# Grams with 53 or 58 stationary columns for a pair, and whole banks moved for three tiles

### What is the reference?

```python
e = jnp.stack([tbl_0[ids[:, 0]], ..., tbl_25[ids[:, 25]]], axis=1)   # [512, 26, 128], f32
combined = jnp.concatenate([e, r_dense_x[:, None, :]], axis=1)       # [512, 27, 128]
interact = jnp.einsum('bfd,bgd->bfg', combined, combined)
z = interact[:, _TRIU_I, _TRIU_J]                                    # 351 pairs, i < j
h = jnp.concatenate([z, r_dense_x], axis=1)                          # [512, 479]
h = jnp.maximum(h @ W_top1 + b_top1, 0.0)                            # 512
h = jnp.maximum(h @ W_top2 + b_top2, 0.0)                            # 256
y = h @ W_top3                                                       # [512, 1]
```

### What does the change do?

The Grams of tiles 0 to 2 take 53 stationary columns (27 of the first sample and 26 of the second, side by side in an `xt_front` without pads), those of tile 3 take 58 (32 and 26, from `xt_last` with pads). Tiles 1 and 2 are moved by whole banks and stored by four transfers of 26 rows, as tile 0 is, whose stores also go from 32 to 26 rows. The one large clearing of pads becomes two clearings on VectorE, of `xt_last` and of the Gram buffer before tile 3. ScalarE's copies that fill both parts of `xt` become two copies. The order of transposes and layer 2 around the Grams of tiles 1 and 2, and that of VectorE and ScalarE, is altered.

```diff
+
+ROWS = SLOTS - 1
...
-BOTH = [t < 1 for t in range(TILES)]
+BOTH = [t < LAST for t in range(TILES)]
...
-        xt = sb("xt", [P, TILES, P, FP])
+        xt_front = sb("xt_front", [P, LAST, P, SLOTS])
+
+        xt_last = sb("xt_last", [P, P, FP])
+        xt = [xt_front[:, t] for t in range(LAST)] + [xt_last]
...
-        grams_stored = [nc.dram_tensor(f"grams{t}", (P, SLOTS * R), F32, kind="Internal").ap() for t in range(LAST)]
+        grams_stored = [nc.dram_tensor(f"grams{t}", (S * ROWS, SLOTS * R), F32, kind="Internal").ap() for t in range(LAST)]
...
-                if BOTH[t]:
-                    for strip in range(S):
-                        rows = slice(FP * strip, FP * (strip + 1))
-                        sp.dma_start(grams_stored[t][rows, :], gram_pair[rows, strip % PAIR, :, :]).then_inc(gram_stored, 16)
-                else:
-                    sp.dma_start(grams_stored[t], gram).then_inc(gram_stored, 16)
+                for strip in range(S):
+                    a, h = divmod(strip, PAIR)
+                    rows = PAIR * FP * a + SLOTS * h
+                    sp.dma_start(grams_stored[t][ROWS * strip:ROWS * (strip + 1), :],
+                                 gram_pair[rows:rows + ROWS, h, :, :]).then_inc(gram_stored, 16)
                 sp.wait_ge(gram_stored, 16 * STORES[t + 1])
...
-                pe.wait_ge(pads_ready, 1)
+                if t == LAST:
+                    pe.wait_ge(pads_ready, 1)
...
-                            mm = pe.matmul(bank_a[PAIR * FP * a:PAIR * FP * (a + 1), q, PAIR * SLOTS * r:PAIR * SLOTS * (r + 1)],
-                                           xt[:, t, p:p + PAIR, :], xt[:, t, p:p + PAIR, 0:SLOTS], start=True, stop=True)
+
+                            rows = (SLOTS if BOTH[t] else FP) + ROWS
+                            mm = pe.matmul(bank_a[PAIR * FP * a:PAIR * FP * a + rows, q, PAIR * SLOTS * r:PAIR * SLOTS * (r + 1)],
+                                           xt[t][:, p:p + PAIR, :].rearrange("d p f -> d (p f)")[:, 0:rows],
+                                           xt[t][:, p:p + PAIR, 0:SLOTS], start=True, stop=True)
...
             look_up(7, range(CHUNKS[7]))
+            turn_groups(2, range(0, 1))
 
             grams(1)
-            turn_groups(2, range(0, 2))
+            turn_groups(2, range(1, 2))
             layer_1(0, True)
-            turn_groups(2, range(2, GROUPS[2]))
+            turn_groups(2, range(2, GROUPS[2] - 1))
             layer_2(0, 0)
+            layer_2(0, 1)
+            turn_groups(2, range(GROUPS[2] - 1, GROUPS[2]))
 
             grams(2)
-            layer_2(0, 1)
             layer_1(1, True)
...
         def move_strips(eng, eng_copy, done, t, strips):
-            may_write_grams(eng, t)
+            eng.wait_ge(gram_cleared, 1)
             for n, (b, e) in enumerate(PIECES[t]):
                 eng.wait_ge(gram_ready, PIECES_READY[t] + n + 1)
                 for strip in strips:
-                    rows = slice(FP * strip, FP * (strip + 1))
+                    rows = slice(FP * strip, FP * strip + ROWS)
                     src = bank_a[rows, b:e, 0:RQ * PAIR * SLOTS].rearrange("p b (r h g) -> p h b g r", h=PAIR, g=SLOTS)
                     last = eng_copy(gram[rows, :, RQ * b:RQ * e].rearrange("p g (b r) -> p b g r", r=RQ), src[:, strip % PAIR])
                 last.then_inc(done, 1)
...
+            def clear_pads():
+                dve.memset(xt_last[:, :, SLOTS:], 0.0).then_inc(pads_ready, 1)
+
+            def clear_gram():
+
+                may_write_grams(dve, LAST)
+                dve.memset(gram, 0.0).then_inc(gram_cleared, 1)
...
-
-            dve.memset(xt[:, :, :, SLOTS:], 0.0).then_inc(pads_ready, 1)
...
+            make_hot(4, range(6, 7))
+            make_hot(5, range(0, 1))
             rest_of_table(10, 0)
-            make_hot(4, range(6, 7))
+            make_hot(5, range(1, 2))
             rest_of_table(10, 1)
-            make_hot(5, range(0, 2))
             rest_of_table(11, 0)
             rest_of_table(11, 1)
-            make_hot(5, range(2, 3))
+            make_hot(5, range(2, 6))
             move_groups(dve, copy, xt_dve, 1, range(0, 2))
-            make_hot(5, range(3, 5))
             move_both(dve, copy, gram_dve, 0, (0, 2))
-            make_hot(5, range(5, 9))
+            make_hot(5, range(6, 9))
             make_hot(6, range(0, 3))
             move_groups(dve, copy, xt_dve, 1, range(2, GROUPS[1]))
             make_hot(6, range(3, 9))
             make_hot(7, range(0, 10))
-
-            move_strips(dve, copy, gram_dve, 1, (0, 1))
-            move_groups(dve, copy, xt_dve, 2, range(0, 2))
+            clear_pads()
+            move_groups(dve, copy, xt_dve, 2, range(0, 1))
+
+            move_both(dve, copy, gram_dve, 1, (0, 2))
+            move_groups(dve, copy, xt_dve, 2, range(1, 2))
             move_h1(0)
-            move_groups(dve, copy, xt_dve, 2, range(2, GROUPS[2]))
+            move_groups(dve, copy, xt_dve, 2, range(2, GROUPS[2] - 1))
             move_h2(0)
-
-            move_strips(dve, copy, gram_dve, 2, (0, 1))
+            move_groups(dve, copy, xt_dve, 2, range(GROUPS[2] - 1, GROUPS[2]))
+
+            move_both(dve, copy, gram_dve, 2, (0, 2))
             move_h1(1)
             move_groups(dve, copy, xt_dve, 3, range(0, 1))
             move_h2(1)
             move_groups(dve, copy, xt_dve, 3, range(1, 3))
             move_h1(2)
             move_groups(dve, copy, xt_dve, 3, range(3, 4))
+            clear_gram()
             move_h2(2)
             move_groups(dve, copy, xt_dve, 3, range(4, GROUPS[3]))
...
-                    cols = slice((a - first) * P, (b - first) * P)
-                    bank = looked_up_bank(u)[:, 0:len(fs), cols]
-                    act.copy(xt[:, a:b, :, k + 1:k + 1 + len(fs)],
-                             bank.rearrange("d k (t p) -> d t p k", p=P)).then_inc(embedded, 1)
+                    bank = looked_up_bank(u)[:, 0:len(fs), 0:unit_width(u)].rearrange("d k (t p) -> d t p k", p=P)
+                    slots = slice(k + 1, k + 1 + len(fs))
+                    e = min(b, LAST)
+                    last = act.copy(xt_front[:, a:e, :, slots], bank[:, a - first:e - first])
+                    if b == TILES:
+                        last = act.copy(xt_last[:, :, slots], bank[:, LAST - first])
+                    last.then_inc(embedded, 1)
...
-            act.copy(xt[:, :, :, 0].rearrange("d t (r s) -> d t s r", s=S),
-                     dense_t[:, :, :, :]).then_inc(dense_placed, 1)
+            act.copy(xt_front[:, :, :, 0].rearrange("d t (r s) -> d t s r", s=S), dense_t[:, 0:LAST, :, :])
+            act.copy(xt_last[:, :, 0].rearrange("d (r s) -> d s r", s=S), dense_t[:, LAST, :, :]).then_inc(dense_placed, 1)
...
             move_look_ups(3)
+            round_table(11)
             move_look_ups(4)
-            round_table(11)
             make_hot(5, 5)
...
-
-            move_strips(act, copy, gram_act, 1, (2, 3))
-            move_groups(act, copy, xt_act, 2, range(0, 2))
+            move_groups(act, copy, xt_act, 2, range(0, 1))
+
+            move_both(act, copy, gram_act, 1, (1, 3))
+            move_groups(act, copy, xt_act, 2, range(1, 2))
             move_h1(0)
-            move_groups(act, copy, xt_act, 2, range(2, GROUPS[2]))
-
-            move_strips(act, copy, gram_act, 2, (2, 3))
+            move_groups(act, copy, xt_act, 2, range(2, GROUPS[2] - 1))
             move_h2(0)
+            move_groups(act, copy, xt_act, 2, range(GROUPS[2] - 1, GROUPS[2]))
+
+            move_both(act, copy, gram_act, 2, (1, 3))
             move_h1(1)
             move_groups(act, copy, xt_act, 3, range(0, 1))
```

More of the change, by code:

```diff
@@ L155, in dlrm_tower @@
         pads_ready = sem("pads_ready")
+        gram_cleared = sem("gram_cleared")
         hi_ready = sem("hi_ready")
@@ L535, in move_groups @@
                     eng.wait_ge(group_ready, n + 1)
-                    eng_copy(xt[:, t, :, slots[0]:slots[0] + len(slots)],
+                    eng_copy(xt[t][:, :, slots[0]:slots[0] + len(slots)],
                              bank_t[:, n % 2, 0:len(slots) * P].rearrange("d (s p) -> d p s", p=P)).then_inc(done, 1)
@@ L585, in make_hot, with rest_of_table @@
                                       row_id[CHUNKS[u]][:, c:c + 1], None, ALU.is_equal).then_inc(hot_dve_ready, 1)
-            def rest_of_table(k, half):
+            def rest_of_table(k, part, parts=2):
                 n, source = SPLITS.index(k), table_rows(k)
-                width = source.shape[1] // 2
-                cols = slice(width * half, width * (half + 1))
+                width = source.shape[1]
+                cols = slice(width * part // parts, width * (part + 1) // parts)
                 dve.wait_ge(hi_ready, n + 1)
@@ L595, in rest_of_table @@
                                          table_hi[(k - 1) % TABLE_RING].bitcast(F32)[:, cols], ALU.subtract)
-                if half == 1:
+                if part == parts - 1:
```

(15 more changed lines are left out.)

### What did one profiled run look like?

How to read it: one execution, slowest core, us unless ns; L and a number is a source line. 1 busy time by engine, 2 the same in 40 slices (tenths; PEclk the granted TensorE clock), 3 DMA queues, 4 the chain that set the end, 5 groups by cost and what they waited for, 6 DMA issues and landing times.

```text
span 102.5 us, 2501 instructions
## 1 busy us (share of the span) xinstructions
PE 98.1 (96%) x1007; PEld 85.6 (84%) x1007; DVE 67.2 (66%) x137; ACT 54.7 (53%) x87; POOL 61.6 (60%) x67
## 2 busy tenths in 40 slices
PE   5999999999999999999999999999999699998992
PEld 5945888868878888899989999999999699957980
DVE  4999899599899999359979457236421223286211
ACT  4495597897977968487343256036414104363030
POOL 2777777777777788777777777777777700000000
DMA  2999979989597699622542422652354300000000
GB/s 40 332 361 400 350 269 273 313 272 332 94 280 297 135 402 372 144 59 53 154 120 65 116 60 58 220 129 57 98 184 103 76 26 0 6 0 0 6 0 1
DMA packets 8761, 16.03 MB, mean 156 GB/s; under 512 B 3821, under 2 KB 4845, under 8 KB 8750
## 3 DMA queue, kind: packets, MB, share of 16 engines
q1 hardware_dynamic: 6686, 11.68, 34.2%
q0 software_dynamic: 1920, 3.94, 15.0%
q10 hardware_dynamic: 144, 0.26, 1.1%
HBM read 14.54 MB, written 1.33 MB: 155 GB/s over the span
## 4 chain that ended last, share of the span: by engine, by line
PE 85%; DMA 5%; DVE 3%; SPq 3%; issue 1%; ACT 1%; DVEq 0%
PE bank_a L360 14%; PE bank_a L362 13%; PE bank_a L399 13%; PE bank_m L440 8%; PE bank_m L360 7%; PE bank_m L362 6%; PE bank_t L379 5%; PE bank_m L324 4%; DMA grams<-raws 4%; PE bank_a L352 4%; PE bank_m L454 4%; DVE raws L574 3%; SPq L289 3%; PE bank_m L430 2%; PE bank_t L463 2%; DMA raws<-grams 1%
## 5 line engine op out<-in xcount | busy, mean ns | idle before, releaser
L315 POOL DMA_INDIRECT x<-in_table,ids_sb x60 | 60.9, 1015 | 19.4 <-issue 16.8
L584 DVE TENSOR_SCALAR hot_dve<-id_rows,row_id 128x1024 fp32r<-128x1024 int16 (+3 forms) x63 | 32.4, 567 | 0.1
L360 PE MATMUL bank_a<-hot_dve,table_hi 128*128 128x512 f32 x52 | 20.9, 401 | 0.0
L362 PE MATMUL bank_a<-hot_dve,table_lo 128*128 128x512 f32 x52 | 20.3, 391 | 0.0
L594 DVE TENSOR_TENSOR table_lo<-raws,table_hi 128x512 fp32r<-128x512 f32 (+1 forms) x22 | 15.5, 718 | 4.6 <-ACT table_hi L736 4.6
L399 PE MATMUL bank_a<-xt 128*64 128x54 f32 x512 | 15.8, 223 | 0.0
L399 PEld LDWEIGHTS bank_a<-xt 128*64 128x64 f32 x512 | 15.3, 138 | 0.5 <-issue 0.2
L574 DVE COPY raws<-bank_a 32x216 f32<-32x216 f32 (+7 forms) x25 | 9.9, 407 | 7.5 <-PE bank_a L399 7.2
L736 ACT CAST table_hi<-raws 128x1024 fp32r<-128x1024 f32 (+1 forms) x11 | 12.2, 1108 | 3.5 <-DMA raws<-in_table 3.5
L440 PE MATMUL bank_m<-raws,w1p_sb 128*128 128x128 f32 x96 | 12.5, 277 | 1.3 <-DMA raws<-grams 0.8
L712 ACT COPY raws<-bank_a 32x216 f32<-32x216 f32 (+6 forms) x24 | 8.7, 375 | 8.8 <-PE bank_a L399 6.2
(11 more groups left out here) (50 smaller groups left out, 102.3 us busy)
## 6 DMA issues: line engine op xcount, KB each, us to landing
raws<-in_table SPq DMA_DIRECT2D x8, 512.0 KB, 5.7
raws<-in_table SPq DMA_DIRECT2D x3, 640.0 KB, 4.4
x<-in_table,ids_sb POOLq DMA_INDIRECT x60, 3.8
grams<-raws SPq DMA_DIRECT2D x2, 432.0 KB
id_rows<-in_onehot_ids SPq DMA_DIRECT2D x3, 256.0 KB, 6.5
w1p_sb<-in_w_pairs SPq DMA_DIRECT2D x1, 768.0 KB
whole<-in_table SPq DMA_DIRECT2D x2, 256.0 KB, 4.3
w_sb<-in_w SPq DMA_DIRECT2D x1, 512.0 KB
```

The costliest lines, as they stand in the source:

```text
L315: pool.indirect_dma_start(x[t % 2][:, s - min(K_OF[t % 2::2]), :], None, tables[f][:, :], bass.IndirectOffsetOnAxis(ap=ids_sb[:, t, f:f + ...
L360: pe.matmul(to, table_hi[(k - 1) % TABLE_RING][:, cols], hot[:, i * width:(i + 1) * width], start=(c == 0), stop=False)
L362: mm = pe.matmul(to, table_lo[(k - 1) % TABLE_RING][:, cols], hot[:, i * width:(i + 1) * width], start=False, stop=(c == CHUNKS[u] - 1))
L584: dve.tensor_scalar(hot_dve[n % RING_DVE][:, 0:width], id_rows[u][:, :], row_id[CHUNKS[u]][:, c:c + 1], None, ALU.is_equal).then_inc(hot_d ...
```

### What were the times without the change?

| what | value |
|---|---|
| median of 3 runs | 104.15 us (103.83 to 104.37) |
| profiled execution, its time and its span | 104.28 us, 102.5 us |
| busy TensorE, its weight loads, VectorE, ScalarE, GpSimd | 98.1, 85.6, 67.2, 54.7, 61.6 us |
| granted clock of TensorE, mean | 1.0 of full speed |
| TensorE's waits: first matmul, layer 1 for a load, layer 1 for a copy | 1.1, 0.8, 0.5 us |
| a whole bank (128 x 432) moved by ScalarE | 0.52 us |
| the six strip moves of tile 2, VectorE and ScalarE | 2.79, 2.48 us |

### What was predicted before the run?

TensorE was taken to bound the kernel; of 2.4 us saved in the Grams, about 0.5 us ahead of the last slot's transpose and 0.36 us in the last Grams remained; forecast 103.5 us, 0.6 us less, within 102.7 to 104.5.

### Did it help?

Slower: a run takes 1.8% more time than it did.

The changed kernel takes 106.14 us (median of 4 runs, 106.00 to 106.34) where the kernel before took 104.17 (median of 4): a ratio of 1.018, 95% interval 1.0137 to 1.0223. It is slower. A ratio here is taken from the fast runs alone, which are those within 1.5% of the fastest of the same kernel, so it can differ from the quotient of the two medians beside it. The profiled execution took 106.00 us, with a span of 104.2 us where it was 102.5.

A forecast was written before the change was run, and what follows sets the result against it.

The forecast's parts named there:

- The weight load paces the Grams: Grams on TensorE: fewer stationary columns save 0.67 us a tile for three tiles, 0.36 us for the last, 2.4 in all.
- Tile 2's Grams still end 0.5 us earlier: TensorE at tile 2: layer 2's second half (0.89 us) and a copy wait (0.56 us) leave only about 0.5 us gained.
- Whole banks save 0.5 us of the move: Behind tile 2's Grams: move some 0.5 us shorter, four store issues about 1.3 us more, fewer bytes; these nearly cancel.
- The wait ahead of layer 1: Tile 2's layer 1: TensorE already waited for the chain of move, store (4.01 us) and load; no length forecast.
- the forecast gain: Whole kernel: 0.6 us less, 103.5 us; chance of faster 0.50.
- The strongest way to a slower time: Grams: moving columns set the pace, nothing saved, later store and new wait add 0.9 us, 105.0 us; chance of slower 0.17.
- The new wait ahead of tile 2's Grams: TensorE idles for VectorE's copy after the last transposes of tile 2: 0.56 us and some latency.
- The gathers end near 82.5 us: GpSimd's last gathers land near 85.3 us, last slot transposed just before 85.93 us: about 0.5 us to win ahead of it.

### Why was the prediction wrong?

The kernel became slower, 106.14 us against 104.17, for two reasons that build on each other. The new order puts layer 2's second half and the last transposes ahead of tile 2's Grams, and so starts the store of these Grams later than it could start: at 72.34 us, against 70.69 with that order put back. With the shorter Grams TensorE reached tile 2's layer 1 sooner and stood still for 2.2 us, where it had been 0.8, until the load landed. On the work after that wait its granted clock fell to 0.50, and layer 1 took 4.57 us instead of 2.94. That fall alone is 1.63 us of the 1.70 us by which the span grew. With the wait filled by matmuls whose results nothing reads, the clock stayed up and the changed kernel took 104.51 us. With the old order of transposes and layer 2 around tile 2's Grams, the wait was 1.26 us, the clock stayed up too, and it took 102.68 us where the kernel before took 103.94 (ratio 0.982, interval 0.9735 to 0.9905).

Point by point:

- *The weight load paces the Grams, so 53 or 58 columns shorten them.* Right, if somewhat smaller. The prediction had 0.67 us a tile for 53 columns and 0.36 for 58; the traces gave 0.59 (3.88 to 3.29) and 0.32 (3.87 to 3.55). Fewer columns alone, 58 in all four tiles of the kernel before, took 103.32 us instead of 103.94. That it is the load which sets the pace rests on this: the passes became shorter with fewer stationary columns, while 54 columns went on moving in each.
- *Tile 2's Grams still end 0.5 us earlier.* Too much. The end came 0.14 us earlier, 71.72 instead of 71.86 us. TensorE was 1.02 us ahead at the end of tile 1's Grams. Then came layer 2's second half (0.89), the wait for VectorE's copy (0.65) and a wait of layer 2 for ScalarE (0.26, which the prediction did not have), against 0.44 us of transposes that now lay before tile 1's Grams. That is 1.37 us more up to the start, which came 0.35 us later than before.
- *Whole banks save 0.5 us of the move, four stores cost 1.3 us more, and with fewer bytes these nearly cancel.* They did not. The last move ended 0.49 us sooner behind the Grams, as forecast. But the store took 4.67 us from first issue to landing (72.34 to 77.01) instead of 4.01, and the last load 1.80 instead of 1.46. So layer 1 came 0.39 us later than before, though the issues began 0.59 us earlier. The forecast set no price on the fewer bytes, and its two figures alone left a loss of 0.8 us.
- *The wait ahead of layer 1.* This is the step that failed. The prediction put the chain of store and load to the account only as a later start, and every matmul behind it at full speed. It did not ask how long TensorE would stand still there, and it put a fall of the clock at nothing without a reason. The two sides of that wait moved apart, TensorE reaching it at 79.6 us instead of 80.7 and the load ending it at 81.84 instead of 81.45. So 0.8 us became 2.2 us, and the lower clock behind it cost 1.63 us. The prediction's own figures held much of this: three blocks of Grams shorter by 0.67 us, less some 0.6 us for the copy, bring TensorE there 1.4 us earlier, while the load was to land 0.5 us earlier, which makes the wait 1.7 us. Without the fall the forecast gain would still have been missing: with the wait filled, the kernel took 104.51 us, about level with the kernel before, as the later load (0.39 us) used up what the last Grams gave (0.32). The strongest way to a slower time that was named had moving columns that pace the Grams, and that was not what happened. The new wait ahead of tile 2's Grams, which it also counted, is real (0.65 us), and the kernel before with the new order alone took 105.13 us instead of 103.94.
- *The gathers end near 82.5 us, which leaves 0.5 us to win.* Wrong too, if without effect on the result. In the kernel before, GpSimd's last gather began at 80.78 us and took 0.94, so it ended at 81.72. With the order put back it began at 80.08 us, the last slot was transposed 1.0 us earlier than in the kernel before, and TensorE did not wait for a gather.

What is left open: the four stores were not tried apart from the whole-bank moves, so how much of the longer store is their issue and how much is traffic beside it is not settled. Nor were the changes around tile 1's Grams and the two clearings tried by themselves.

### What carries over to other kernels?

When an engine is made faster ahead of a transfer it waits for, work out the length of the new wait, from both its ends, and not only the moment at which it ends; for TensorE look at the granted clock behind it. Independent work that can fill such a wait should stay behind the point that starts the transfer: layer 2's second half, moved ahead of it, delayed the store by its own 0.89 us and was no longer there to do while the transfer ran. A last transpose right before the matmul that needs it exposes the copy between them, here 0.65 us.

### What did the runs show of the hardware?

Ahead of the same layer five of the kernels waited 0.7, 0.8, 0.9, 1.3 and 2.2 us with nothing to run. Only in the one with 2.2 us did the clock fall. It fell not during the wait (1.00) but some time after work had begun again: it was still 1.00 up to 82.4 us, and 0.81 in the mean from 81.8 to 83.0. No run has a wait between 1.3 and 2.2 us. The Trainium skill, "TensorE: Matmul & The Clock Gate", section "HAM oscillation — how this bites in real kernels", describes matmuls that start throttled after a wait for DMA and an extra time of half the throttled duration. On the extra time the trace agrees: the share of the clock that was missing from 81.8 to 86 us adds up to 1.71 us (0.19 x 1.2, 0.50, 0.50 and 0.48), beside the 1.63 us that the layer lost. On the start it differs, and the measurement decides: the layer began at the full clock.

The pace of the Grams, in passes that go to the two halves of the columns, went from 30.2 ns a pass (3.87 us over 128) with 64 stationary columns to 27.7 with 58 and 25.7 with 53, about 0.41 ns a column, though 54 columns are moving in all three. A load's own record got shorter too (ns, least, median and most; before, then after):

```profile
L399 PEld LDWEIGHTS bank_a<-xt x512: 133/138/138, 43.3 to 90.4; 128*64 128x64 f32 x171
...
L407 PEld LDWEIGHTS bank_a<-xt_front x384: 123/129/129, 43.1 to 71.4; 128*53 128x53 f32 x192
...
L407 PEld LDWEIGHTS bank_a<-xt_last x128: 128/133/133, 88.8 to 92.1; 128*58 128x58 f32 x128
```

The Trainium skill, section "LDWEIGHTS (loading the stationary operand)" of the same page, has the load's time in proportion to its columns, at 1.2 columns per ns; by an estimate from that page 11 columns would be 9.2 ns. The single load agrees in what a column costs: 138 to 129 ns, 9 ns less for 11 columns. The pace changed by only half of that, 4.5 ns. That the loads of the two halves overlap would account for the half, but no run shows it.
